# Window attention: masks from ScalarE's relu, sums from TensorE, scaled queries from GpSimd

## The edit

ScalarE overwrites each tile of `near` with relu(threshold - value), which is zero for the keys that are kept (`excess`); it does so for one group of four tiles at a time, at set places between its other work. VectorE then masks four tiles in one instruction, by `near <= 0`, and without a sum; in batches after the first it does so after the gather of the batch before. TensorE turns a group of tiles as soon as it is masked, and sums the unnormalised weights with a second matmul against ones into a bank of its own. ScalarE makes the inverse of the sums as exp(-ln(sum)) in `share`, and `gather` multiplies the contexts by it. GpSimd no longer normalises weights; it scales the queries of batches 2 to 7, which ScalarE did before. The four tiles of batch 0 that are searched exactly keep their form of mask, without the sum.

```diff
@@ -1609,12 +1609,13 @@
         hsel_2m = sb("hsel_2m", [P, NH1])
         heb_m = sb("heb_m", [P, C])
         bandb = sb("bandb", [P, 4 * WK], BF16)
-        w_sum = sb("w_sum", [P, 16])
-        w_inv = sb("w_inv", [P, 16])
+        key_ones = sb("key_ones", [P, BQ])
+        share = packs[2][:, 0:512]
         eps8 = sb("eps8", [P, 1])
         NBT = NGR // 4
         GONE = -3.0e38
         NORM_BANK = 4
+        TOTAL_BANK, DECODE_BANK = 6, 7
         FIRST_VALUES = 4
 
         def window_vector(v, chain):
@@ -1622,6 +1623,7 @@
             v.memset(eps8[:, :], 1e-8).then_inc(sem("band_ready"), 1)
             v.tensor_copy(bandb[:, :], w("band")).then_inc(sem("band_ready"), 1)
             v.tensor_tensor(w("decoder"), w("decoder"), mod[:, 1, 2, :], ALU.mult).then_inc(sem("band_ready"), 1)
+            v.memset(key_ones[:, :], 1.0).then_inc(sem("band_ready"), 1)
             layernorm_rows(v, chain, NCH - 1, hn)
             cols_ready(v, "d", 1)
             v.tensor_copy(hT[:, 0:PAD], hT[:, PAD:PAD + 1].to_broadcast([P, PAD])).then_inc(sem("hT_padded"), 1)
@@ -1701,19 +1703,20 @@
                 v.wait_ge(sem("taken"), counts["taken"])
                 v.wait_ge(sem("top8_ready"), 64 * (b + 1))
                 v.wait_ge(sem("closeness_ready"), b + 1)
-                for i in range(16):
-                    o = weight[b % 2][:, i, :]
-                    if i < exact:
-                        v.scalar_tensor_tensor(o, left_all[:, i, :], 0.5 * GONE, o, ALU.is_lt, ALU.mult,
-                                               accum_out=w_sum[:, i:i + 1]).then_inc(sem("tile_summed"), 1)
+                if b > 0:
+                    gather(v, chain, b - 1)
+                for g in range(4):
+                    if 4 * g < exact:
+                        for i in range(4 * g, 4 * g + 4):
+                            o = weight[b % 2][:, i, :]
+                            v.scalar_tensor_tensor(o, left_all[:, i, :], 0.5 * GONE, o, ALU.is_lt, ALU.mult)\
+                                .then_inc(sem("tile_kept"), 1)
                     else:
-                        v.scalar_tensor_tensor(o, nb[:, i, :], top8[:, i, 7:8], o, ALU.is_ge, ALU.mult,
-                                               accum_out=w_sum[:, i:i + 1]).then_inc(sem("tile_summed"), 1)
-                v.wait_ge(sem("tile_summed"), 16 * (b + 1))
-                chain(v.tensor_scalar(w_sum[:, :], w_sum[:, :], 1e-8, None, ALU.add))
-                if b > 0:
-                    v.wait_ge(sem("weights_ready"), b)
-                v.reciprocal(w_inv[:, :], w_sum[:, :]).then_inc(sem("sums_ready"), 1)
+                        tiles = slice(4 * g, 4 * g + 4)
+                        o = weight[b % 2][:, tiles, :]
+                        v.wait_ge(sem("excess_ready"), 16 * b + 4 * (g + 1) - EXACT)
+                        v.scalar_tensor_tensor(o, nb[:, tiles, :], 0.0, o, ALU.is_le, ALU.mult)\
+                            .then_inc(sem("tile_kept"), 4)
                 window_out(v, chain, b)
             for b in range(NBT, NBT + 2):
                 window_out(v, chain, b)
@@ -1724,7 +1727,7 @@
             c = (b - 4) // 2
             if b == NBT:
                 fp4_input(v, chain, c)
-            if 1 <= b <= NBT:
+            if b == NBT:
                 gather(v, chain, b - 1)
             if b % 2 == 0 and 0 <= c + 1 < NCH:
                 part = ctx_T[:, (c + 1) * CH:(c + 2) * CH]
@@ -1736,8 +1739,15 @@
             if b % 2 == 1 and 0 <= c < NCH:
                 v.wait_ge(sem("decoded"), c + 1)
                 rows = slice(4 * c, 4 * c + 4)
-                chain(v.tensor_tensor(x[:, rows, :], bank(6 + c % 2).rearrange("p (t c) -> p t c", c=C), x[:, rows, :], ALU.add))
+                chain(v.tensor_tensor(x[:, rows, :], bank(DECODE_BANK).rearrange("p (t c) -> p t c", c=C), x[:, rows, :], ALU.add))
                 layernorm_stats(v, c)
+
+        def scale_queries(g, b):
+
+            g.wait_ge(sem("near_made"), 4 * (b - 1))
+            for k in range(NH1):
+                g.tensor_scalar(scaled[:, b % 2, k, :], q_T[:, PAD + b * BATCH:PAD + (b + 1) * BATCH],
+                                hsel_2m[:, k:k + 1], None, ALU.mult).then_inc(sem("queries_scaled"), 1)
 
         def window_pool(g):
 
@@ -1753,10 +1763,8 @@
             g.wait_ge(sem("heb_scaled"), 1)
             g.tensor_tensor(heb_T[:, :], heb_T[:, :], q_T[:, PAD:TP], ALU.mult).then_inc(sem("heb_in_ready"), 1)
             for b in range(NBT):
-                nb = weight[b % 2][:, :, :]
-                g.wait_ge(sem("sums_ready"), b + 1)
-                g.tensor_tensor(nb, nb, w_inv[:, :].unsqueeze(2).to_broadcast([P, 16, WK]), ALU.mult)\
-                    .then_inc(sem("weights_ready"), 1)
+                if b + 2 < NBT:
+                    scale_queries(g, b + 2)
                 if b >= 3 and b % 2 == 1:
                     rstd_pool(g, (b - 3) // 2)
             rstd_pool(g, NCH - 1)
@@ -1764,10 +1772,12 @@
         def gather(v, chain, b):
 
             v.wait_ge(sem("contexts_made"), 4 * (b + 1))
+            v.wait_ge(sem("share_ready"), b + 1)
+            chain(v.tensor_tensor(share, bank(4 + b % 2), share, ALU.mult))
             if b == 0:
                 v.wait_ge(sem("heb_ready"), 1)
             dst = ctx_T[:, 256 * b:256 * b + 256].rearrange("p (k q) -> p k q", q=BQ)
-            src = bank(4 + b % 2).rearrange("p (k j q) -> p k j q", j=2, q=BQ)
+            src = share.rearrange("p (k j q) -> p k j q", j=2, q=BQ)
             for j in range(2):
                 v.scalar_tensor_tensor(dst, src[:, :, j, :], w("parity", j, j + 1), dst, ALU.mult, ALU.add)\
                     .then_inc(sem("contexts_used"), 1)
@@ -1807,13 +1817,13 @@
                 s.activation(query_norm[:, k % 4, (k // 4) * WK:(k // 4 + 1) * WK],
                              hsel_m[:, k:k + 1].to_broadcast([P, WK]), ACT.Copy).then_inc(sem("norm_weights_made"), 1)
             copy_values(range(FIRST_VALUES // 2, FIRST_VALUES))
-            s.wait_ge(sem("band_ready"), 3)
+            s.wait_ge(sem("band_ready"), 4)
 
             def copy_near(b):
                 for g in range(4):
                     s.wait_ge(sem("near_made"), 4 * b + g + 1)
                     if b >= 2:
-                        s.wait_ge(sem("tile_summed"), 16 * (b - 1))
+                        s.wait_ge(sem("tile_kept"), 16 * (b - 1))
                         s.wait_ge(sem("weights_turned"), 4 * (b - 2) + 4)
                     tiles = slice(4 * g, 4 * g + 4)
                     s.activation(near[:, b % 2, tiles, :].rearrange("p a b -> p (a b)"),
@@ -1828,39 +1838,54 @@
                 chain(s.activation(o, o, ACT.Sqrt, bias=eps8[:, :]))
                 s.activation(o, o, ACT.Exp, scale=-1.0).then_inc(sem("closeness_ready"), 1)
 
+            def excess(b, g):
+
+                s.wait_ge(sem("top8_ready"), 64 * b + 16 * (g + 1))
+                for i in range(4 * g, 4 * g + 4):
+                    o = near[:, b % 2, i, :]
+                    s.activation(o, o, ACT.Relu, bias=top8[:, i, 7:8], scale=-1.0).then_inc(sem("excess_ready"), 1)
+
             copy_near(0)
             closeness(0)
             s.wait_ge(sem("q_norm_held"), 2)
             chain(s.activation(ctx_T[:, :], ctx_T[:, :], ACT.Ln))
             s.activation(ctx_T[:, :], ctx_T[:, :], ACT.Exp, scale=-0.5).then_inc(sem("q_norm_root"), 1)
+            excess(0, 1)
             copy_near(1)
+            excess(0, 2)
             copy_values(range(FIRST_VALUES, NB // 4))
             closeness(1)
 
+            excess(0, 3)
             for c in range(NCH):
                 s.wait_ge(sem("heb_made"), c + 1)
                 i = s.activation(ctx_T[:, c * CH:(c + 1) * CH], bank(4 + c), ACT.Copy)
             i.then_inc(sem("heb_ready"), 1)
 
-            def scale_queries(b):
-
-                s.wait_ge(sem("near_made"), 4 * (b - 1))
-                for k in range(NH1):
-                    s.activation(scaled[:, b % 2, k, :], q_T[:, PAD + b * BATCH:PAD + (b + 1) * BATCH], ACT.Copy,
-                                 scale=hsel_2m[:, k:k + 1]).then_inc(sem("queries_scaled"), 1)
-
             for b in range(NBT):
-                if b + 2 < NBT:
-                    scale_queries(b + 2)
+                if b > 0:
+                    if b + 1 >= NBT:
+                        for g in range(3):
+                            excess(b, g)
+                    excess(b, 3)
                 for g in range(4):
                     k = 4 * b + g
                     s.wait_ge(sem("weights_turned"), k + 1)
                     if k >= 2:
                         s.wait_ge(sem("contexts_made"), k - 1)
                     s.activation(w_T[0:WK, k % 2, :], bank(2 + k % 2)[0:WK, :], ACT.Copy).then_inc(sem("w_T_ready"), 1)
+                s.wait_ge(sem("contexts_made"), 4 * (b + 1))
+                if b > 0:
+                    s.wait_ge(sem("contexts_used"), 2 * b)
```

(20 more changed lines are left out.)

## The computation

```python
wsq  = (kw - q_h[:, :, None, :])**2 * metric[:, h]      # kw: the 64 positions of the window
dist = jnp.sqrt(wsq.sum(-1) + 1e-08)
dist = jnp.where(mask[None], dist, jnp.inf)
neg, loc = jax.lax.top_k(-dist, 32)                     # the 32 nearest of 64
infl = jnp.exp(neg)
infl = infl / (infl.sum(-1, keepdims=True) + 1e-08)
context = jnp.einsum('btk,btkd->btd', infl, nv) + gate * 0.1 * (qhat @ Hm)
outs.append(q_h * context)                              # all heads, then @ decoder
```

## Where the time went without the edit

| | us |
|---|---|
| median of 3 runs | 1108.99 |
| the profiled execution: own time / span | 1109.69 / 1108.1 |
| busy: TensorE matmul | 819.8 (74%) |
| busy: VectorE | 806.2 (73%) |
| busy: ScalarE | 679.9 (61%) |
| busy: GpSimd | 254.5 (23%) |
| VectorE busy in 860 to 890 us, of 30 | 29.74 |
| ScalarE busy in 860 to 890 us, of 30 | 17.82 |

### Profiler output for the unedited kernel

How to read it: one execution, slowest core, us unless ns; L and a number is a source line. 1 busy time by engine, 2 the same in 40 slices (tenths; PEclk the granted TensorE clock), 3 DMA queues, 4 the chain that set the end, 5 groups by cost and what they waited for, 6 DMA issues and landing times. The chain is left out here.

```text
span 1108.1 us, 16935 instructions
## 1 busy us (share of the span) xinstructions
PE 819.8 (74%) x5899; PEld 395.4 (36%) x5899; DVE 806.2 (73%) x2730; ACT 679.9 (61%) x1055; POOL 254.5 (23%) x159
## 2 busy tenths in 40 slices
PE   2754676677786687889899999998877665662676
PEld 1311232233323122222222224655665454441445
DVE  6799999998997745352323324454798999999796
ACT  7584555657566478979999993322566556551352
POOL 2035966666682000000000000000140010100100
PEclk7886998999899799999999999998888778775787
DMA  3000000000012612103000000000000000000001
GB/s 115 0 1 0 0 1 0 0 1 0 1 39 51 129 67 62 29 1 90 1 1 1 1 1 1 1 1 2 1 2 2 1 3 1 2 2 0 1 1 38
DMA packets 14283, 18.12 MB, mean 16 GB/s; under 512 B 1136, under 2 KB 13040, under 8 KB 13936
## 3 DMA queue, kind: packets, MB, share of 16 engines
q1 hardware_dynamic: 14192, 16.97, 6.3%
HBM read 12.47 MB, written 4.49 MB: 15 GB/s over the span
## 5 line engine op out<-in xcount | busy, mean ns | idle before, releaser
L1216 ACT ACTIVATE arena<-ps 128x1024 f32<-128x1024 f32 (+3 forms) x320 | 262.1, 922 | 48.7 <-PE ps L1278 32.4
L771 POOL TENSOR_TENSOR arena<-arena 128x1024 f32<-128x1024 f32 x64 | 151.9, 2374 | 79.3 <-DVE arena L459 59.0
L459 DVE TENSOR_TENSOR_SCAN arena<-ps,arena 128x512 f32<-128x512 f32 x128 | 155.0, 1253 | 5.8 <-ACT ps L550 5.4
L715 PE MATMUL ps<-arena,pack 128*128 128x512 f32 x256 | 132.9, 644 | 2.5 <-DVE arena L466 2.5
L1253 PE MATMUL ps<-arena 51*128 51x512 bf16 (+3 forms) x576 | 93.3, 362 | 24.5 <-ACT arena L1216 20.6
L550 ACT ACTIVATE ps<-arena 128x512 f32<-128x512 f32 x128 | 86.7, 689 | 36.7 <-DVE arena L459 36.3
L702 PE MATMUL ps<-arena 96*128 96x512 bf16 x128 | 42.9, 418 | 87.7 <-DVE arena L466 76.0
L1062 DVE TENSOR_TENSOR arena<-arena 128x256 f32<-128x256 f32 x128 | 51.6, 423 | 74.5 <-ACT arena L1216 73.1
L1278 PE MATMUL ps<-arena 128*32 128x512 f32 (+3 forms) x768 | 87.0, 525 | 5.8 <-DVE arena L1062 4.9
L536 ACT ACTIVATE arena<-ps 128x512 f32<-128x512 f32 x64 | 38.2, 596 | 73.4 <-PE ps L702 73.3
L466 DVE TENSOR_TENSOR arena<-arena,ps 128x1024 f32<-128x1024 f32 x64 | 78.2, 1222 | 3.6 <-PE ps L715 1.4
(11 more groups left out here) (329 smaller groups left out, 1610.9 us busy)
## 6 DMA issues: line engine op xcount, KB each, us to landing
arena<-k_parts_dram SPq DMA_DIRECT2D x48, 64.0 KB
arena<-q_parts_dram SPq DMA_DIRECT2D x36, 64.0 KB
pack<-in_pack_dram SPq DMA_DIRECT2D x1, 1600.0 KB, 16.4
q_parts_dram<-pack SPq DMA_DIRECT2D x4, 384.0 KB, 2.6
k_parts_dram<-pack SPq DMA_DIRECT2D x4, 384.0 KB, 3.4
pack<-in_pack_dram SPq DMA_DIRECT2D x1, 1238.5 KB, 5.9
out_dram<-x SPq DMA_DIRECT2D x4, 256.0 KB, 2.3
pack<-in_pack_dram SPq DMA_DIRECT2D x1, 833.5 KB, 4.6
```

Of the source, the lines that this page charges most:

```text
L459: v.tensor_tensor_scan(states[:, it % 2, hf, :], bank(DECAY_BANK + hf), inflow[:, it % 2, hf * TC:(hf + 1) * TC], first, ALU.mult, ALU.add ...
L715: i = pe.matmul(bank(SUM_BANK + hf), ident, read[:, it % 2, hf * TC:(hf + 1) * TC], start=False, stop=n == NST - 1)
L771: g.tensor_tensor(inflow[:, it % 2, :].rearrange("p (a t) -> p a t", a=2), du[:, :, c * TC:(c + 1) * TC], b_wide[:, it % 2, :].unsqueeze(1 ...
L1216: s.activation(probs[:, k % 4, :, q0:CH], b[:, :, q0:CH], ACT.Exp, scale=HD ** -0.5)\
```

## Measured

New time over old: 1.0138, so slower.

The changed kernel takes 1124.8 us (median of four runs, 1123.94 to 1128.0) against 1107.86 before (median of four, 1105.6 to 1111.62). It is slower by 17 us, a ratio of the two medians of 1.0153; the ratio put on record for the pair is 1.0138, with a 95% interval of 1.0115 to 1.016. The profiled execution took 1124.19 us and its span is 1122.5, 14.4 more than before.

A forecast was written before the change was run, and what follows sets the result against it. VectorE was taken to set the pace in the window stage, with ScalarE's program order delaying its masks: 1109 + 25 lost - 11 given back = 1123, less about 1 for GpSimd's normalisation: 1122 us, range 1109 to 1135.

The forecast's parts named there:

- GpSimd's normalisation that leaves the last batch: Last batch: GpSimd no longer normalises weights there, taking about 1 us off the forecast, 1123 to 1122.
- the two larger terms: Window stage: 25 us lost up to the end of batch 1, and about 11 us given back over six batches.
- Batch 0: Last four tiles' excess, behind value copies and closeness(1), comes at about 842.6, so search 1 starts 16 us later.
- Batch 1: Third and fourth excess stand behind distances, copies and closeness(2); masks end near 875 instead of 850, 25 us behind.
- the contexts with twice the matmuls: TensorE, before batch 1's last masks: contexts follow heb_ready at about 844.6 and end near 854.
- The gain after batch 1: Six batches after batch 1 give back about 11 us, at about 24.5 us a batch; before 26, 34 with a quantisation.
- the round through ScalarE: Chain of mask, turn, contexts, distances, copies, closeness, excess: about 24.5 us a batch, beside VectorE's own 23 to 25.
- VectorE's own saving: Window stage: shorter masks and faster product, less the share multiply, could win VectorE about 17 us over seven batches.
- The way to the other side: TensorE answers faster with more to do, batch 1 does not wait again, VectorE keeps 17 us: 1105; chance of faster 0.13.

## Looking back

### Why the prediction was right

**The main cause of the outcome** is that VectorE waits 34.5 us for ScalarE's relu, against some 19 us that it saves (34.5 less the 15.5 us by which its last mask comes later; its busy time fell by 16 us, and 4.2 us of waits for ScalarE's distance copies are gone). The relu of a batch stands, in ScalarE's program order, behind the copies and the closeness (the exponential that finishes the weights) of the next batch. Before, the masks needed no more than a closeness that ended 5.5 us before they began (in batch 2), so work of ScalarE's that comes later than that stops VectorE.

Three runs show it. With VectorE masking against the threshold again, the relu left out and all else as changed, the kernel took 1110.3 us, no different from before (ratio 0.9973 to 1.0011). With the last relu group of batch 0 alone moved forward it took 1125.9 us: the wait left batch 0 and came back in batch 1 (34.7 us in sum, 8.6 of them for the share, the inverse of the sums). With closeness behind the relu groups it took 1118.3 us, so this change of order alone gave back about half of the loss. For the rest there is no run that separates the causes; in the traces the round of TensorE and ScalarE from batch 1 to batch 2 takes 25.7 us with the relu in either place and 22.8 without it.

**The direction and the time.** Forecast were 1122 us and a slower kernel, by a loss of 25 us up to the end of batch 1, of which 11 come back, and 1 more for GpSimd's normalisation that leaves the last batch. Measured were 1124.8 us, with 21.8 lost, 6.3 won back, and 1.1 less between the last mask and the end of the span (15.5 and 14.4 us later). The mechanism was the one forecast; that the total came so near is in part luck, since the two larger terms are off by 3 and 5 us and nearly cancel.

**Batch 0.** The prediction read from ScalarE's order, where the value copies and closeness of batch 1 stand ahead, that the last relu group would come at 842.6, 16 us after VectorE was ready. It ended at 842.6, and VectorE waited 16.5 us.

**Batch 1.** Forecast was a last mask near 875, 25 us behind; it ended at 871.5, 21.8 behind. The term that was mis-sized is the contexts with twice the matmuls: they were to end near 854 and ended at 851.1. From the first turning to the start of the next distances they took 6.5 us, less than the 8.2 of before, although they hold twice the matmuls. TensorE's timeline, before and after:

```profile
841.88 1.94 PE L1951 MATMUL ps<-pack 128*96 128x128 f32 x8 [3.86 <-ACT hn L1842]
845.53 0.66 PE L1961 MATMUL ps<-pack,arena 96*32 96x64 f32 x16 [1.70 <-ACT pack L1860]
...
850.08 0.50 PE L1917 MATMUL ps<-bandb,identb 128*128 128x384 bf16 x1
```

```profile
844.62 1.94 PE L1977 MATMUL ps<-pack 128*96 128x128 f32 x8 [4.92 <-ACT hn L1862]
...
851.12 0.34 PE L1942 MATMUL ps<-bandb,identb 128*128 128x384 bf16 x1
```

Before, ScalarE scaled queries for 3.3 us ahead of its first copy of turned weights, and TensorE waited 1.70 us for that copy; now GpSimd scales them, and this wait is gone.

**The gain after batch 1.** Forecast were 11 us; it was 6.3 (21.8 down to 15.5). The prediction put the round through ScalarE at 24.5 us a batch; its copies of turned weights in batches 1 and 2 began at 870.75 and 896.49, 25.7 us apart. VectorE therefore went on waiting in batches 2 to 6, 11.8 us in sum. This error and that of batch 1 nearly cancel (3 us too much lost, 5 us too much won back).

**VectorE's own saving** was sized well: masks of 1.9 us for 2.0 forecast, the multiply by the share 0.72 for 0.7, and the product of two SBUF operands 0.68 us without GpSimd's normalisation beside it, where it had taken 2.52 (and 0.69 once in the kernel before, with GpSimd idle). The Trainium skill, page "SBUF — State Buffer", section "Who interferes with whom", states that a VectorE instruction with two SBUF inputs contends with a GpSimd instruction that reads SBUF; these numbers agree.

**The way to the other side** was that TensorE would answer faster and batch 1 not wait again. TensorE did answer 3 us sooner than forecast, but batch 1 still waited 5.5 us, for ScalarE.

### What to carry to other kernels

When work moves from a busy engine to an idler one, look at the place in the program order where it lands: everything ahead of it there becomes part of the busy engine's chain. Here the old mask needed only something that ScalarE had ended 5.5 us before, and the new one needs something that stands behind the next batch's work. The moved work also lengthens the idler engine's own round, here from 22.8 to 25.7 us, past the 22.7 us that VectorE itself needed. A single wait in the trace may be only the first place where such a chain shows; moving it is a cheap test, and if the sum of the waits stays the same, as 34.5 and 34.7 us here, that one place is not the cause by itself.

### What the runs showed of the hardware

Masking tile by tile costs VectorE nearly the same with and without the running sum: sixteen masks with it began 0.24 us apart, and sixteen without it took 3.76 us, about 0.23 each. Leaving the sum out thus saves little by itself; what saved time was one instruction for four tiles (558 ns for 384 columns against 315 for 96).

One relu on 128x96 with a bias for each partition takes ScalarE 362 ns, and four in a row 1.16 us. The Trainium skill, page "ScalarE: Activation LUTs", section "What ACT_TABLE_LOAD costs", gives 280 ns and 0.833 ns a column for such an instruction; an estimate from that is 360 ns, and the trace agrees.

GpSimd needs 963 ns in the mean to scale 128x256 queries, ScalarE needed 496; at eight a batch the profile shows no wait for them.

From 843 to 852 us, TensorE's granted clock was 0.69 in the mean after the change, part of it at each of its two levels (1.2 and 2.4 GHz), where matmuls followed each other from 844.6 on; before it was 0.52, nearly all at the lower level, where TensorE had waited 1.70 us for ScalarE's copy until 845.5. This, too, is in the 6.5 us that the contexts took instead of 8.2: four turnings (x4) took 1.09 us at 847.52 and 0.64 at 849.16.
